# A cross term moved from ScalarE to two fused VectorE operations, and one-off work of a pipeline's fill handed to other engines

## Chip, cores and metric

The kernel runs on the 8 cores of one Trainium2 chip, the same program on each, on 16 of the 128 sequences. The metric is the device time of the slowest core in microseconds. All computation is in float32 (products of the experts in two float32r parts).

## What is computed

Two decoder layers over x (128 x 64 tokens x 128 features). Only the first layer matters here: attention with 16 heads of 8 features, a cross term, and a mixture of 8 experts with a shared one. Each sublayer takes the layer norm of the running x and adds its result to x:

```python
x = x + L0_attn(_layernorm(x), ...)          # softmax attention, 16 heads, bias from a mask
x = x + L0_xattn(_layernorm(x), ctx, ctx)    # the cross term
x = x + L0_ffn(_layernorm(x), ...)           # router, top 2 of 8 experts, shared expert

def L0_xattn(q, k, v):                       # r_t = 0.9 r_(t-1) + k_t * v_t
    return q * r
```

So the cross term is ((x - mean) * rstd) * r, added to x. The layer norm has no gain or offset here.

## The kernel before

A core holds 1024 tokens as NT = 8 tiles of 128 tokens; JT = 4 tiles make one half of 512. `first_layer` writes a list of instructions for each engine by hand. `at_ticks(eng, *stages)` walks through ticks 0, 1, 2, ...; a stage `(start, n, fn)` runs `fn(tick - start)` in n ticks from `start`, and within one tick the stages run in the order in which they stand in the list. Each engine runs its list in order, so what stands behind a waiting instruction waits too. Engines meet through semaphores.

In the fill, tile i passes through: `scores(i)` (TensorE, tick i, into one pair of banks), `shift(i)` (VectorE, tick i: a maximum, L759, and a subtraction, L762), `exponentials(i)` (ScalarE, tick i), `turn_weights(i)` (TensorE, tick i + 1), `evacuate_weights(i)` (ScalarE), `weigh_values(i)` (tick i + 2), `normalise(i)` (VectorE, tick i + 3), `turn_outputs(i)`, `evacuate_outputs(i)`, `project_outputs(i)`, and `residual(i)` (VectorE, tick i + 3), which adds the attention to x and ends with the statistics of the next norm (L138, L143). `scores(i + 1)` waits for `shifted_ready` of tile i.

The cross term of tile i then takes three engines. GpSimd inverts (`cross_invert`, tick i + 3): spread = variance + EPS (L152), rstd = spread to the power of -0.5 (L153), shift = -mean * rstd (L155). ScalarE applies it (`normalise_cross`, tick i + 4, L184). VectorE multiplies by r and adds to x (`cross(i)`, tick i + 5, L792 and L794), and takes the statistics of the expert norm. That one goes through `expert_invert` (GpSimd, tick i + 5), `normalise_front` (ScalarE, from tick 5), `turn_front` (TensorE, L591, from tick 6), `front` (ScalarE, L992 and L993) and `part_rows` (GpSimd, L418). `late(tick, fn)` runs tiles 0 to 4 in successive ticks, leaves one tick out, and goes on with tiles 5 to 7. `part_rows(3)` stands first in GpSimd's list of its tick, 6 + JT - 1 = 9.

GpSimd also works at `part_up` (L424, from tick 4), `bias_rows` (L411, ticks 2 and 5), and four `combine` steps (L443 to L451, ticks 2 to 5). The keys are spread by head over VectorE, ScalarE and GpSimd as `BY_DVE, BY_ACT, BY_POOL` say: for the first half 4, 1 and 3 heads, for the second 1, 4 and 3. The running sum r (`run_context`, a scan on VectorE, L779, ticks 0 and 1) waits for `square_context` (ScalarE, ticks 0 and 1), and is turned and copied to `rT` in ticks 2 and 3.

The experts begin in tick BODY = 10 with `hidden_products` (TensorE, L43 to L45). `hidden_products(0)` needs `front_low` of the first four tiles; in the list `gate_logits(0)` stands ahead of it, which needs `front_ready` of four tiles and `out_ready` of all eight. In ticks 8 and 9 TensorE runs filler products (`busy_after_scores`, L531).

Of the kernel before, what the change touches and what calls it, by code (L numbers as in the profile page):

```python
# [18 lines left out]
NT = TOK // TILE  # L19
# [99 lines left out]
def layer_norm(sb, sems, name, n, twice=False):  # L119
# [40 lines left out]

    def invert_first(pool):
# [25 lines left out]
    return set_up, measure, invert, apply, invert_first, shift_first  # L187


def first_layer(nc, io, kept, early):  # L190
# [4 lines left out]
    with phase(nc, "one") as (sb, ps, sem, sems, open_block):  # L195
# [72 lines left out]
        norm_set_up, norm_measure, norm_invert, norm_apply, norm_invert_first, norm_shift_first = layer_norm(sb, sems, "ln", JT)  # L268
        cross_set_up, cross_measure, cross_invert, cross_apply, *_ = layer_norm(sb, sems, "cln", 1)
# [16 lines left out]
            crossed_ready, multiplied, x2_ready = sems(  # L286
                "wide_ready", "brow_done", "brow_ready", "rows_biased", "squared", "r_ready", "r_done", "rT_ready", "ao_done",
                "aoT_ready", "y_done", "x1_ready", "crossed_ready", "multiplied", "x2_ready")
# [22 lines left out]
        BY_DVE, BY_ACT, BY_POOL = (range(0, 4), range(0, 1)), (range(4, 5), range(1, 5)), (range(5, HP), range(5, HP))  # L311
# [64 lines left out]
        def _(pool):  # L376
# [76 lines left out]
            def combine(k):  # L453
# [3 lines left out]
                for n, step_of in enumerate(COMBINED[k]):  # L457
                    if at + n:
# [4 lines left out]
            at_ticks(pool, (6 + JT - 1, 1, lambda _: part_rows(JT - 1)), (5, NT, lambda i: expert_invert(pool, i)),  # L463
                     (2, 1, lambda _: spread_keys(1)),
                     (3, NT, lambda i: cross_invert(pool, i)), *late(6, lambda i: i == JT - 1 or part_rows(i)),
# [5 lines left out]
        def _(pe):  # L471
# [193 lines left out]
            def ask(k):  # L665
# [10 lines left out]
                for hf in range(2):  # L676
                    n, at = 2 * k + hf, slice(hf * S, (hf + 1) * S)
                    for c in range(2):
# [17 lines left out]
                     (3, NT, project_outputs), (2, NT, weigh_values), *late(6, turn_front), (2, 2, turn_context),  # L696
# [8 lines left out]
        def _(dve):  # L705
# [50 lines left out]

            def shift(i):
# [23 lines left out]
            def residual(i):  # L781
# [4 lines left out]
                cross_measure(dve, row, i)  # L786

            def cross(i):
                mid = lambda t: crossed[:, t % 2, :]
                dve.wait_ge(crossed_ready, i + 1)  # L790
                dve.wait_ge(rT_ready, i // JT + 1)
                dve.tensor_tensor(mid(i), rT[:, i, :], mid(i), ALU.mult).then_inc(multiplied, 1)  # L792
                dve.wait_ge(multiplied, i + 1)
                dve.tensor_tensor(row(i), row(i), mid(i), ALU.add).then_inc(x2_ready, 1)  # L794
                dve.wait_ge(x2_ready, i + 1)
                expert_measure(dve, row, i)
# [79 lines left out]
            def queries_next(n):  # L876
# [20 lines left out]
            at_ticks(dve, (3, NT, normalise), *each(LOGITS[:1], route_scores), (BODY, 2 * EX, products), (5, NT, cross), (0, NT, shift),  # L897
                     (3, NT, residual),
                     (2, 1, lambda _: spread_keys(1)), (1, 1, bias_row), (0, 2, run_context),
# [7 lines left out]
        def _(act):  # L907
# [4 lines left out]

            def normalise_cross(i):

# [1228 lines left out]
```

## Time and profile before

| | |
|---|---|
| median of three timed runs | 384.3 us (382.38 to 419.5) |
| profiled execution | 382.57 us |
| its span, slowest core (core 2) | 380.8 us, cores 376.6 to 380.8 |
| TensorE busy | 339.4 us (89%) |
| VectorE busy | 263.0 us (69%) |
| ScalarE busy | 220.0 us (58%) |
| GpSimd busy | 162.0 us (43%) |

The span runs from a core's first to its last instruction; the run's time lies 1.77 us above the longest one. Busy shares are means over a fill, a stretch of experts and a second layer, which have different limits. The columns of the views are told where the rows stand.

### The profile page before, as it was taken

What the parts mean: (1) busy time and instruction counts of PE and PEld (TensorE: products, weight loads), DVE (VectorE), ACT (ScalarE), POOL (GpSimd) and SP (SyncE); (2) the same over time, 40 slices, a digit from 0 to 9 for tenths busy, and PEclk for the clock granted to TensorE, in tenths of its full rate; (3) what the DMA queues carried; (4) which work ended last, traced back from release to release, by engine and by line L of the source; (5) the groups of instructions that cost most, each with busy time, mean ns of one, the idle gap of its engine ahead of it and who ended that gap; (6) DMA issues with size and microseconds to landing.
All of it is one profiled execution on the core that took longest, in us unless ns stands there. A gap on an engine that the chain in (4) does not pass through costs nothing. (4 is left out here: it accounts for less than half of the span.)

```text
span 380.8 us, 9443 instructions; the slowest of 8 cores (376.6 to 380.8 us)
## 1 busy us (share of the span) xinstructions
PE 339.4 (89%) x3633; PEld 267.5 (70%) x3633; DVE 263.0 (69%) x588; ACT 220.0 (58%) x416; POOL 162.0 (43%) x238
## 2 busy tenths in 40 slices
PE   2878978988999999978899988889999999999994
PEld 0445656766887887554778776867676788988884
DVE  4666687569979887468995459678663468665554
ACT  4976746467797787846568655246756544222220
POOL 5423478643824445558566317629930220000000
PEclk9998988999999999999999999899999999999999
DMA  7700002130000000074000002000301010000000
GB/s 187 233 2 1 3 3 71 75 93 3 0 3 0 3 1 0 3 185 153 3 3 3 0 14 103 2 2 3 114 0 57 0 57 2 2 0 29 0 2 28
DMA packets 4669, 13.69 MB, mean 36 GB/s; under 512 B 1289, under 2 KB 1426, under 8 KB 4370
## 3 DMA queue, kind: packets, MB, share of 16 engines
q1 hardware_dynamic: 4626, 13.10, 11.5%
q8 instruction: 29, 0.48, 0.5%
q14 instruction: 14, 0.11, 0.1%
HBM read 12.57 MB, written 0.52 MB: 34 GB/s over the span
## 5 line engine op out<-in xcount | busy, mean ns | idle before, releaser
L1978 ACT ACTIVATE kept_qT<-two_bank 128x512 f32<-128x512 f32 x32 | 19.0, 598 | 45.5 <-PE two_bank L45 45.4
L1811 DVE TENSOR_TENSOR kept_qT<-two_bank,kept_qT 128x512 f32<-128x512 f32 x32 | 21.8, 690 | 21.8 <-PE two_bank L45 19.8
L436 POOL TENSOR_TENSOR kept_x<-one_key_memory,kept_x 128x512 f32<-128x512 f32 x19 | 25.5, 1340 | 26.1 <-ACT one_key_memory L1016 22.0
L43 PE MATMUL one_bank<-kept_xnT_high,one_up_high 128*128 128x512 f32 x72 | 29.6, 411 | 3.8 <-DVE one_key_memory L846 3.6
L846 DVE SCALAR_TENSOR_TENSOR one_key_memory<-one_bank,one_up_b,one_key_memory 128x512 f32<-128x512 f32 x36 | 26.1, 746 | 9.6 <-ACT one_key_memory L1016 9.4
L1638 PEld LDWEIGHTS two_bank<-two_key_memory,kept_qT 128*128 128x128 f32 x256 | 30.6, 192 | 1.4 <-issue 0.3
L1638 PE MATMUL two_bank<-two_key_memory,kept_qT 128*128 128x128 f32 x256 | 31.1, 275 | 0.2 <-DVE kept_x L1824 0.2
L1016 ACT ACTIVATE one_key_memory<-one_bank,one_up_b 128x512 f32<-128x512 f32 x36 | 24.4, 694 | 9.8 <-PE one_bank L45 8.7
L45 PE MATMUL one_bank<-kept_xnT_high,one_up_low 128*128 128x512 f32 x72 | 28.2, 392 | 0.0
L44 PE MATMUL one_bank<-kept_xnT_low,one_up_high 128*128 128x512 f32 x72 | 28.1, 391 | 0.0
L43 PE MATMUL two_bank<-kept_xnT_high,two_up_high 128*128 128x512 f32 x64 | 26.4, 413 | 0.1
L45 PE MATMUL two_bank<-kept_xnT_high,two_up_low 128*128 128x512 f32 x64 | 25.2, 394 | 0.0
L44 PE MATMUL two_bank<-kept_xnT_low,two_up_high 128*128 128x512 f32 x64 | 25.0, 391 | 0.0
L1038 ACT ACTIVATE one_key_memory<-one_bank,one_cw 128x128 f32<-128x128 f32 x64 | 18.2, 375 | 5.8 <-PE one_bank L647 5.6
L647 PEld LDWEIGHTS one_bank<-one_down_memory,one_key_memory 128*128 128x128 f32 x144 | 18.0, 191 | 2.5 <-issue 0.8
L1347 POOL TENSOR_TENSOR two_e<-two_e,two_inv 128x1024 f32<-128x1024 f32 x8 | 15.2, 1905 | 10.4 <-DVE two_inv L1751 10.4
L1340 POOL TENSOR_TENSOR two_scored<-two_scored,two_top 128x1024 f32<-128x1024 f32 x8 | 15.2, 1903 | 9.7 <-DVE two_top L1744 9.6
L1824 DVE SCALAR_TENSOR_TENSOR kept_x<-two_bank,two_cw,kept_x 128x128 f32<-128x128 f32 x64 | 17.9, 343 | 1.9 <-PE two_bank L1638 1.6
L1315 POOL TENSOR_TENSOR two_scored<-two_scored,two_top 128x1024 f32<-128x1024 f32 x8 | 15.2, 1904 | 8.8 <-DVE two_top L1681 8.6
L647 PE MATMUL one_bank<-one_down_memory,one_key_memory 128*128 128x128 f32 x144 | 19.0, 277 | 0.0
L43 PEld LDWEIGHTS one_bank<-kept_xnT_high,one_up_high 128*128 128x128 f32 x72 | 13.6, 188 | 7.4 <-issue 5.1
L1588 PEld LDWEIGHTS two_bank<-two_wout,two_oT_memory 128*64 128x64 f32 x256 | 13.9, 137 | 3.6 <-issue 3.3
(329 smaller groups left out, 921.6 us busy)
## 6 DMA issues: line engine op xcount, KB each, us to landing
one_up<-in_up SPq DMA_DIRECT2D x3, 768.0 KB, 7.8
two_ao_memory<-in_up SPq DMA_DIRECT2D x4, 512.0 KB, 4.3
two_wout<-in_xout SPq DMA_DIRECT2D x1, 1024.0 KB, 11.8
two_key_memory<-in_down SPq DMA_DIRECT2D x1, 1024.0 KB, 6.4
kept_latent_w<-in_latent_w SPq DMA_DIRECT2D x1, 576.0 KB, 8.1
one_down_memory<-in_down SPq DMA_DIRECT2D x1, 576.0 KB, 5.7
kept_x<-in_x SPq DMA_DIRECT2D x2, 256.0 KB, 5.2
one_r_memory<-in_ctxT SPq DMA_DIRECT2D x1, 512.0 KB, 8.4
```

What stands on the lines that cost most here:

```text
L43: pe.matmul(out, w_high, m_high, start=True, stop=False)
L44: pe.matmul(out, w_high, m_low, start=False, stop=False)
L45: return pe.matmul(out, w_low, m_high, start=False, stop=True)
L436: pool.tensor_tensor(rows, weighed[:, n % RING], rows, ALU.add).then_inc(added, 1)
L647: last = pe.matmul(bank[:, EXPERT_BANK + n % 2, at], hidden[:, m % R, at], down[:, y, :], start=True, stop=True)
L846: dve.scalar_tensor_tensor(out=prod[:, m % R, hf, :], in0=bank[:, H_BANK + 2 * hf + 1, :], scalar=up_b[:, ei, 2 * hf + 1:2 * hf + 2], in1= ...
L1016: act.activation(first[:, m % R, hf, :], bank[:, H_BANK + 2 * hf, :], ACT.Identity, bias=up_b[:, ei, 2 * hf:2 * hf + 1]).then_inc(first_re ...
L1038: last = act.activation(weighed[:, n % RING, j, :], product[:, j, :], ACT.Copy, scale=cw[:, s * JT + j, y:y + 1])
L1638: last = pe.matmul(bank[:, EXPERT_BANK + m % 2, at], hidden[:, m % RING, c, at], down[:, m % E, c, :], start=(c == 0), stop=(c == 1))
L1811: dve.tensor_tensor(hidden[:, m % RING, hf, :], bank[:, H_BANK + 2 * hf + 1, :], first[:, m % RING, hf, :], ALU.mult)\
L1824: last = dve.scalar_tensor_tensor(out=row(t), in0=bank[:, EXPERT_BANK + m % 2, j * P:(j + 1) * P], scalar=cw[:, t, ei:ei + 1], in1=row(t), ...
L1978: act.activation(first[:, m % RING, hf, :], bank[:, H_BANK + 2 * hf, :], ACT.Silu).then_inc(first_ready, 1)
```

## The change

The cross term: `cross_invert` becomes `invert_only` (spread and power, no shift). `residual(i)` on VectorE goes on with `centre`: (x - mean) * r, one fused operation that waits for the moments and for `rT`. `cross(i)` becomes `add_scaled`: centred * rstd + x, one fused operation that waits for GpSimd's rstd. `normalise_cross` on ScalarE, its semaphore and the separate product are gone.

The ticks: `cross` and `expert_invert` move from i + 5 to i + 4, `normalise_front` from 5 to 4, and `turn_front`, `front` and `part_rows` from 6 to 5 (`part_rows(3)` from 9 to 8). BODY stays at 10.

The one-off work: of the second half's key spreads ScalarE keeps 1 of 4 and GpSimd has 6 instead of 3. `values(1)` goes to VectorE, tick 0. `run_context` moves to ticks 1 and 2. On ScalarE `square_context` stands behind `exponentials` in its tick.

```diff
+    def invert_only(pool, i):
+        at = slice(i * n, (i + 1) * n)
+        start, then = chain_of(pool, inverting, 1, apart_pool)
+        start(i)
+        pool.wait_ge(moments_done, i + 1)
+        apart(pool, apart_pool)
+        then(pool.tensor_scalar(spread[:, at], moments[:, at, 1], 1.0, EPS, ALU.mult, ALU.add))
+        pool.tensor_tensor(rstd[:, at], spread[:, at], power[:, :], ALU.pow).then_inc(shift_done, 1)
+
+    def centre(dve, out, row, by, i, done):
+
+        dve.wait_ge(moments_done, i + 1)
+        dve.scalar_tensor_tensor(out=out, in0=row, scalar=moments[:, i, 0:1], in1=by, op0=ALU.subtract, op1=ALU.mult).then_inc(done, 1)
+
+    def add_scaled(dve, row, centred, i, done):
+
+        dve.wait_ge(shift_done, i + 1)
+        dve.scalar_tensor_tensor(out=row, in0=centred, scalar=rstd[:, i:i + 1], in1=row, op0=ALU.mult, op1=ALU.add).then_inc(done, 1)
...
-        BY_DVE, BY_ACT, BY_POOL = (range(0, 4), range(0, 1)), (range(4, 5), range(1, 5)), (range(5, HP), range(5, HP))
+        BY_DVE, BY_ACT, BY_POOL = (range(0, 4), range(0, 1)), (range(4, 5), range(1, 2)), (range(5, HP), range(2, HP))
...
-            at_ticks(pool, (6 + JT - 1, 1, lambda _: part_rows(JT - 1)), (5, NT, lambda i: expert_invert(pool, i)),
+            at_ticks(pool, (5 + JT - 1, 1, lambda _: part_rows(JT - 1)), (4, NT, lambda i: expert_invert(pool, i)),
                      (2, 1, lambda _: spread_keys(1)),
-                     (3, NT, lambda i: cross_invert(pool, i)), *late(6, lambda i: i == JT - 1 or part_rows(i)),
+                     (3, NT, lambda i: cross_invert(pool, i)), *late(5, lambda i: i == JT - 1 or part_rows(i)),
...
-                     (3, NT, project_outputs), (2, NT, weigh_values), *late(6, turn_front), (2, 2, turn_context),
+                     (3, NT, project_outputs), (2, NT, weigh_values), *late(5, turn_front), (2, 2, turn_context),
...
+            def values(s):
+                dve.wait_ge(cleared, 2)
+                dve.wait_ge(v_done, s + 1)
+                for c in range(2):
+                    into, products = values_of(s, c)
+                    last = dve.tensor_copy(into, products)
+                last.then_inc(values_ready, 1)
...
                 cross_measure(dve, row, i)
+                dve.wait_ge(rT_ready, i // JT + 1)
+                cross_centre(dve, crossed[:, i % 2, :], row(i), rT[:, i, :], i, multiplied)
 
             def cross(i):
-                mid = lambda t: crossed[:, t % 2, :]
-                dve.wait_ge(crossed_ready, i + 1)
-                dve.wait_ge(rT_ready, i // JT + 1)
-                dve.tensor_tensor(mid(i), rT[:, i, :], mid(i), ALU.mult).then_inc(multiplied, 1)
                 dve.wait_ge(multiplied, i + 1)
-                dve.tensor_tensor(row(i), row(i), mid(i), ALU.add).then_inc(x2_ready, 1)
+                cross_add(dve, row(i), crossed[:, i % 2, :], i, x2_ready)
...
-            at_ticks(dve, (3, NT, normalise), *each(LOGITS[:1], route_scores), (BODY, 2 * EX, products), (5, NT, cross), (0, NT, shift),
+            at_ticks(dve, (3, NT, normalise), *each(LOGITS[:1], route_scores), (BODY, 2 * EX, products), (4, NT, cross), (0, NT, shift),
                      (3, NT, residual),
-                     (2, 1, lambda _: spread_keys(1)), (1, 1, bias_row), (0, 2, run_context),
+                     (2, 1, lambda _: spread_keys(1)), (1, 1, bias_row), (1, 2, run_context), (0, 1, lambda _: values(1)),
...
-                     (0, 1, lambda _: keys(1)), (0, 1, lambda _: [values(s) for s in range(2)]),
-                     (0, 2, square_context), (3, NT, evacuate_outputs), (1, NT, evacuate_weights), (1, 1, lambda _: queries(1)),
-                     (0, NT, exponentials), (2, 1, lambda _: spread_keys(1)), (2, 2, evacuate_context), *late(6, front),
-                     (3, UP_RING, part_up), (BODY + 1, EX - UP_RING, lambda k: part_up(UP_RING + k)), (4, NT, normalise_cross),
-                     *late(5, normalise_front), *each(LOGITS[1:], lambda _: route_exponentials(1), 1), *each(MIX, evacuate_mix),
+                     (0, 1, lambda _: keys(1)), (0, 1, lambda _: values(0)),
+                     (3, NT, evacuate_outputs), (1, NT, evacuate_weights), (1, 1, lambda _: queries(1)),
+                     (0, NT, exponentials), (0, 2, square_context), (2, 1, lambda _: spread_keys(1)), (2, 2, evacuate_context), *late(5, front),
+                     (3, UP_RING, part_up), (BODY + 1, EX - UP_RING, lambda k: part_up(UP_RING + k)),
+                     *late(4, normalise_front), *each(LOGITS[1:], lambda _: route_exponentials(1), 1), *each(MIX, evacuate_mix),
```

## Rows read from the trace of the kernel before

**Rows 1.** Cores: span from first to last instruction, mean granted TensorE clock.
```profile
core 2: 380.8 us, clock 0.982
...
core 6: 380.2 us, clock 0.990
```

**Rows 2.** Busy time by stretch, core 0: length, then each engine, PEclk, DMA.
```profile
62.00:73.00 11.00, 9.65 (x105) 7.87 (x106) 6.16 (x24) 6.58 (x17) 8.80 (x20) 1.00 0.36 127
...
90.00:230.00 140.00, 129.69 (x1718) 103.64 (x1717) 107.58 (x219) 100.10 (x209) 75.33 (x97) 1.00 0.10 32
```

**Rows 3.** The same view, core 2, after its last scores.
```profile
64.00:75.00 11.00, 10.21 (x102) 8.08 (x100) 6.25 (x21) 6.05 (x17) 7.69 (x18) 0.87 0.39 127
```

**Rows 4.** Timeline, VectorE, core 0: start us, us, line, tile; idle before.
```profile
55.13 1.23 DVE L762 TENSOR_TENSOR early_scored<-one_bank,one_top 128x1024 f32<-128x1024 f32 x1
...
57.03 0.18 DVE L143 BATCH_NORM_AGGREGATE one_cln_moments<-one_cln_stats 128x2 f32<-128x6 f32 x1
...
58.72 0.29 DVE L792 TENSOR_TENSOR one_r_memory<-one_rT,one_r_memory 128x128 f32<-128x128 f32 x1 [1.04 <-ACT one_r_memory L184]
...
59.04 0.29 DVE L794 TENSOR_TENSOR kept_x<-kept_x,one_r_memory 128x128 f32<-128x128 f32 x1
...
59.91 1.19 DVE L759 TENSOR_REDUCE one_top<-one_bank 128x16 f32<-128x1024 f32 x1
...
61.13 1.22 DVE L762 TENSOR_TENSOR early_scored<-one_bank,one_top 128x1024 f32<-128x1024 f32 x1
```

**Rows 5.** Timeline, GpSimd, core 0, first inversion of the cross term.
```profile
39.24 0.19 POOL L152 TENSOR_SCALAR one_cln_spread<-one_cln_moments 128x1 f32<-128x1 f32 x1 [6.60 <-DVE one_cln_moments L143]
...
39.51 0.56 POOL L153 TENSOR_TENSOR one_cln_rstd<-one_cln_spread,one_cln_power 128x1 f32<-128x1 f32 x1
...
40.39 0.73 POOL L444 TENSOR_TENSOR kept_sums<-kept_sums 128x256 f32<-128x256 f32 x1
```

**Rows 6.** Timeline, ticks 0 to 3, core 0: ScalarE, TensorE, then VectorE.
```profile
22.12 2.60 ACT L940 ACTIVATE early_vblock<-one_bank 64x512 f32<-64x512 f32 x4 [0.46 <-PE one_bank L502]
...
23.89 0.73 PE L525 MATMUL one_bank<-one_mask_parts,kept_same 128*128 128x512 f32 x2
...
25.41 1.22 DVE L779 TENSOR_TENSOR_SCAN one_r_memory<-one_decay,one_r_memory 128x512 f32<-128x512 f32 x1 [2.81 <-ACT one_r_memory L978]
...
27.78 1.22 DVE L762 TENSOR_TENSOR early_scored<-one_bank,one_top 128x1024 f32<-128x1024 f32 x1
...
36.43 1.22 DVE L762 TENSOR_TENSOR early_scored<-one_bank,one_top 128x1024 f32<-128x1024 f32 x1
```

**Rows 7.** Timeline, core 0: ScalarE in tick 2, TensorE waiting in tick 3.
```profile
34.32 2.54 ACT L946 ACTIVATE one_key_memory<-one_down_memory,one_project_w 128x512 f32<-128x512 f32 x4
...
37.56 0.49 PE L582 MATMUL one_bank<-one_project_w,early_angle_memory 128*128 128x128 f32 x2 [1.45 <-ACT early_angle_memory L987]
```

**Rows 8.** Timeline, GpSimd and VectorE at once, core 0, then a GpSimd row.
```profile
46.21 1.27 POOL L424 TENSOR_TENSOR one_up_low<-one_up,one_up_high 128x512 fp32r<-128x512 f32 x1
...
46.23 1.40 DVE L794 TENSOR_TENSOR kept_x<-kept_x,one_r_memory 128x128 f32<-128x128 f32 x1
...
64.80 0.51 POOL L418 TENSOR_TENSOR kept_xnT_low<-kept_xnT,kept_xnT_high 128x128 fp32r<-128x128 f32 x1
```

**Rows 9.** Timeline, GpSimd, core 0, the long steps of tick 5.
```profile
53.06 1.37 POOL L411 TENSOR_TENSOR kept_x<-kept_x,one_brow 128x512 f32<-128x512 f32 x1
...
55.62 2.38 POOL L451 TENSOR_TENSOR kept_latent_w<-kept_latent_w 128x1024 f32<-128x1024 f32 x1
```

**Rows 10.** Timeline, TensorE, core 0: turn_front in tick 8, first expert product.
```profile
66.74 0.33 PE L591 MATMUL one_bank<-one_project_w,one_r_memory 128*128 128x128 f32 x1
...
72.76 0.48 PE L43 MATMUL one_bank<-kept_xnT_high,one_up_high 128*128 128x512 f32 x1
```

**Rows 11.** Timeline, TensorE, first expert product of core 2 and core 6.
```profile
75.32 0.48 PE L43 MATMUL one_bank<-kept_xnT_high,one_up_high 128*128 128x512 f32 x1
...
76.19 0.48 PE L43 MATMUL one_bank<-kept_xnT_high,one_up_high 128*128 128x512 f32 x1
```

More of the change, by code:

```diff
@@ L185, in apply @@
         last.then_inc(done, 1)
-    return set_up, measure, invert, apply, invert_first, shift_first
+    return set_up, measure, invert, apply, invert_first, shift_first, invert_only, centre, add_scaled
 def first_layer(nc, io, kept, early):
@@ L266, in first_layer @@
         o_ps = bank[:, O_BANK, 0:HP * 2 * W].rearrange("p (h w) -> p h w", w=W)
-        norm_set_up, norm_measure, norm_invert, norm_apply, norm_invert_first, norm_shift_first = layer_norm(sb, sems, "ln", JT)
-        cross_set_up, cross_measure, cross_invert, cross_apply, *_ = layer_norm(sb, sems, "cln", 1)
+        norm_set_up, norm_measure, norm_invert, norm_apply, norm_invert_first, norm_shift_first, *_ = layer_norm(sb, sems, "ln", JT)
+        cross_set_up, cross_measure, _, _, _, _, cross_invert, cross_centre, cross_add = layer_norm(sb, sems, "cln", 1)
         expert_set_up, expert_measure, expert_invert, expert_apply, *_ = layer_norm(sb, sems, "eln", 1)
@@ L285, in first_layer @@
         wide_ready, brow_done, brow_ready, rows_biased, squared, r_ready, r_done, rT_ready, ao_done, aoT_ready, y_done, x1_ready, \
-            crossed_ready, multiplied, x2_ready = sems(
+            multiplied, x2_ready = sems(
                 "wide_ready", "brow_done", "brow_ready", "rows_biased", "squared", "r_ready", "r_done", "rT_ready", "ao_done",
-                "aoT_ready", "y_done", "x1_ready", "crossed_ready", "multiplied", "x2_ready")
+                "aoT_ready", "y_done", "x1_ready", "multiplied", "x2_ready")
         rows_ready, front_done, front_high, front_ready, front_low, logits_done, route, exped, cw_set, cw_ready, c_done, c_ready = sems(
@@ L911, in normalise @@
                 norm_apply(act, lambda t: xn0[:, t, :], row, s, xn_ready, of=range(JT) if s else range(BY_VECTOR.start))
-            def normalise_cross(i):
-                wait(act, x2_ready, i - 1)
-                cross_apply(act, lambda t: crossed[:, t % 2, :], row, i, crossed_ready)
             def normalise_front(i):
```

## The prediction

> **What bounds the kernel now.** I read the cores first: core 2 has the longest span, core 6 is 0.6 us behind it, and core 2 shows a lower mean clock [rows 1]. Then I read the stretches. From the experts on, TensorE is busy for 129.69 of 140 us and every other engine is clearly below it [rows 2]: a microsecond saved before the first expert product moves everything after it, and nothing saved behind it on another engine counts. On core 2 the distance from the first expert product (75.32) to the end of its span is 380.8 - 75.32 = 305.5 us, on core 6 380.2 - 76.19 = 304.0 us [rows 1, 11]. So the question is when the first `hidden_products` starts. The page's own time of the run is 382.57 us, 1.77 us over the span of its slowest core; the median of the three timed runs is 384.3, 1.7 above the profiled run. I sum against 382.57.
>
> I work on core 0, whose rows show the full level of the clock (2.4 GHz) after the last scores, 1.00 against 0.87 on core 2 [rows 2, 3]. Cores 0 and 2 differ by 75.32 - 72.76 = 2.56 us at the first expert product [rows 10, 11]. That is what the low level (1.2 GHz) costs in the fill.
>
> The fill (ticks 0 to 9) is a loop between two engines: `scores(i+1)` on TensorE needs `shifted_ready(i)` from VectorE, and there is one bank pair for the scores. I write S(i) for the end of `shift(i)`. S(6) = 55.13 + 1.23 = 56.36, S(7) = 61.13 + 1.22 = 62.35: a cycle of 5.99 us [rows 4]. Between them VectorE waits 1.04 us in front of L792, for ScalarE's `normalise_cross`. This is the wait that the change takes away. From S(7) to the first expert product are 72.76 - 62.35 = 10.4 us [rows 4, 10].
>
> **The cycle after the change.** VectorE's moments of the cross norm are there at 57.03 + 0.18 = 57.21, S + 0.85 [rows 4]. GpSimd starts 0.21 us after moments (39.03 to 39.24 in the first inversion) and its power ends at 39.51 + 0.56 = 40.07, 1.04 after them; the third operation (`shift`) falls away [rows 5]. With 0.03 to wake VectorE, `rstd` is usable at S + 1.92. Meanwhile VectorE does `centre` (a two-input operation like L792, about 0.3, and some 0.15 for the wait on its own moments) and `normalise`, which fit into those 1.07 us. `add_scaled` takes the place of L794, and from L794 to the next L759 are 59.91 - 59.04 = 0.87 us [rows 4]. The shift itself is 61.13 + 1.22 - 59.91 = 2.44. Cycle: 1.92 + 0.87 + 2.44 = 5.23 us instead of 5.99, if nothing else is late. I cost the fused forms like the unfused ones: from 0.29 (L792) up to the wait-free 0.3 or so of L794. Seven of them at 0.05 more would be 0.35 us.
>
> **What comes up against it.** `rstd` now comes from GpSimd straight before GpSimd's next long operation on two SBUF tiles. The trace has this meeting: L424 ran 46.21 to 47.48, L794 began 0.02 us later and took 1.40 instead of 0.29 [rows 8, 4]. So a two-input VectorE operation that starts just behind a GpSimd one waits it out: it costs about the GpSimd operation less 0.16. After an inversion GpSimd goes on at once (L444 at 40.39 behind L155), VectorE wakes some 0.03 later, so GpSimd wins the race. What follows `cross_invert` in GpSimd's list: tick 3 `combine` (0.73), tick 4 `part_up` (1.27), ticks 5 to 7 `part_rows` (0.46 to 0.51), tick 8 `part_up` again [rows 5, 8]. Costs at `add_scaled`: 0.57, 1.1, 0.27 each, 1.1; the other bound is nothing.
>
> The Trainium skill (SBUF — State Buffer, Who interferes with whom) says that a VectorE instruction with two SBUF inputs contends with a GpSimd instruction that reads SBUF, and that whoever issues first holds the port for the whole instruction. This trace agrees, with 1.40 against 0.29 [rows 8, 4]. By that rule `add_scaled` pays wherever GpSimd is first; without it the sum below would be 3.1 us lower.
>
> **Ticks 0 to 3.** Today VectorE idles 2.81 us in tick 0 for `square_context`, which stands behind four copies of `values` (2.60 us), although `scores(1)` are complete at 23.89 + 0.73 = 24.62 [rows 6]. After: two of the copies go to VectorE in that gap (0.65 each by ScalarE's rows, say 1.4 in all, done by 24.5), the scan goes to tick 1. `shift(1)` starts at 24.7 and S(1) = 27.2, instead of 27.78 + 1.22 = 29.0: 1.8 us earlier. I do not carry all of it to S(3): `turn_weights(1)` now waits for `exponentials(1)`, behind `queries(1)`, and the scans fill ticks 1 and 2. Between S(3) = 35.85 (all kept) and 37.65 (none) [rows 6] I take 36.4. In tick 2 ScalarE's four spreads (2.54 us) become one; TensorE's 1.45 us wait for `evacuate_outputs` in tick 3 goes with them [rows 7], so `scores(4)` no longer start late. GpSimd takes the three spreads behind its own of tick 2, where it has nothing to do before `bias_rows(0)`. At most they last 1.27 us each, as L424 on a tile of that size [rows 8]; even 3.8 us would only push `bias_rows(0)`, which `residual(0)` needs no earlier than S(3). I cost them at nothing.
>
> From there each S adds 5.23 and its block: S(4) = 36.4 + 5.8 = 42.2; S(5) = 42.2 + 6.3 = 48.5; S(6) = 48.5 + 5.5 = 54.0. In tick 4 a cross term stands where none stood before.
>
> **GpSimd is late once.** In tick 5 it runs behind `cross_invert(2)` (done at S(5) + 1.9): `part_rows` 0.46, a yield to `add_scaled` 0.15, `bias_rows(1)` 1.37, `part_up` 1.27, `combine` 2.38 [rows 8, 9], then `expert_invert(2)` 1.25 with its gap and `cross_invert(3)` 0.85 [rows 5]. That ends at S(5) + 9.7 = 58.2. Today the cross term of that tile is needed one tick later; after the change VectorE wants it at S(6) + 1.9 = 55.9 and waits 2.3 us. S(7) = 58.2 + 0.03 + 0.27 + 0.87 + 2.44 = 61.8, only 0.55 before today's 62.35.
>
> **Ticks 8 and 9.** `part_rows(3)` stands first in tick 8 of GpSimd's list (tick 9 today). It needs the front that TensorE turns at the end of tick 8: 66.74 today, S(7) + 4.4 [rows 10]; turned and copied at about S(7) + 5.25 (0.33 for the turn and about 0.5 for the copies, an estimate from operations of that size). Behind it wait `expert_invert(4)` and `cross_invert(5)`: 5.25 + 0.5 + 1.25 + 0.9 = S(7) + 7.9. Then `add_scaled(5)` behind `part_up(4)`: 1.40, done + 9.3; statistics 0.55; `residual(6)` with its moments 0.9, `centre` 0.3, `normalise(7)` 0.6; then `gate_logits`, which needs all eight outputs, 0.9. Sum: first expert product at S(7) + 12.6, where today it is + 10.4. The front that comes a tick earlier gains nothing, because `gate_logits` waits for `normalise(7)`, still in tick 10.
>
> First expert product: 61.8 + 12.6 = 74.4 against 72.76, 1.6 us later. In ticks 10 and 11 the cross term is 0.3 shorter and `centre(7)` is 0.45 longer; the product at 72.76 sees neither, and I take -0.2 with bounds 0.3 either way. DMAs: none is added; the one load tied to a moved step waits for `part_up(2)`, which comes earlier. Like for like +1.4: span of core 6 381.6, of core 2 between 380.8 + 1.4 = 382.2 and 2.56 less. I take 381.7; with 1.77, **383.4 us**.
>
> **Rivals.**
> - *Race won by VectorE.* No block anywhere: S(5) = 46.9, GpSimd's queue still ends at S(5) + 9.5, S(7) = 59.8, first product S(7) + 11.5 = 71.3: 1.5 less than today, with the body 1.7: 380.9. For it: a gap of only 0.02 to 0.08 us decides. Against: all of L794's meetings went GpSimd's way.
> - *The change does what it says* and GpSimd's queue is never late: five cycles of 5.23, S(7) = 57.3, then 10.4 as today: 5 us less, 377.4. Against: GpSimd's 9.7 us of listed work in two cycles of 5.2.
> - *Slower: the low clock level in ticks 2 and 8 on the slowest core.* TensorE now pauses over 2 us before S(7) and again for `cross(5)`; core 2 lost 2.56 us by two such drops. Place: the turns and the filler behind the last scores, which head the chain to the front(3). If both come on the core that sets the time, 383.4 + 2.6 = 386.0. It decides once the first expert product of the slowest core lies behind 77.5.
>
> **How the numbers follow.** Forecast 0.58, race won 0.16, as meant 0.08, low clock 0.18. The range 380.0 to 387.0 holds the forecast, the first and the third rival and leaves out the second with some tails. Two per cent are 7.7 us, about what a measurement of this kernel can tell from no change; no case reaches that. Faster 0.02, same 0.94, slower 0.04.
>
> **What would show it.** S(1) 1.8 us earlier; L946 once, not four times, in tick 2; the VectorE wait on ScalarE in front of the cross term gone; `add_scaled` at 1.4 us in ticks 5 and 9 and 0.55 in ticks 6 to 8; a VectorE wait on GpSimd of over 2 us before the last shift and over 1.5 us in tick 9. I am wrong if `add_scaled` stays at 0.3 throughout, or if the last inversions come within 1.1 us of their moments.

## The result, and the profile after

| | before | after |
|---|---|---|
| median | 382.88 us, 6 runs | 387.0 us, 6 runs |
| ratio | | 1.0108, 95% interval 1.008 to 1.0137 |
| profiled execution | 382.57 us | 386.11 us |
| spans of the cores | 376.6 to 380.8 us, mean 378.9 | 382.0 to 384.3 us, mean 383.2 |

The change makes the kernel 1.1% slower, 4.1 us by the medians. Forecast were 0.8 us (0.2%), and the median lies on the upper edge of the range of 380.0 to 387.0. The ratios leave out executions in a slower state (one half of the chip at a lower clock and over 1% longer, or over 1.5% above the kernel's fastest), which the medians keep. All eight cores have become slower in the profiled execution, at clocks of 0.968 to 0.982, where before had 0.982 to 0.995. The cores view after:

```profile
core 0: 383.7 us, clock 0.973
...
core 4: 384.3 us, clock 0.968
core 5: 384.3 us, clock 0.968
```

I cut each core's span of the profiled execution at four events of its timelines: S(0), S(7), the start of the first `hidden_products` (H0) and of the seventh (H6). Means over the eight cores, in us; every kernel tried further down has its line here, so that it can be read beside the others.

| kernel | start to S(0) | S(0) to S(7) | S(7) to H0 | H0 to H6 | H6 to end | mean span | ratio to before (95%) |
|---|---|---|---|---|---|---|---|
| before | 23.3 | 40.4 | 10.8 | 27.9 | 276.5 | 378.9 | |
| after | 22.7 | 38.8 | 15.5 | 29.8 | 276.3 | 383.2 | 1.0108 (1.008 to 1.0137) |
| rows_later | 23.0 | 38.8 | 12.6 | 27.8 | 276.4 | 378.7 | 1.0089 (1.0056 to 1.0123) |
| heads_later | 23.0 | 37.1 | 13.3 | 30.1 | 277.0 | 380.6 | 1.0048 (1.0027 to 1.0069) |
| both_later | 23.0 | 37.1 | 10.9 | 28.7 | 276.6 | 376.2 | 0.9951 (0.9926 to 0.9976) |
| up_first | 23.1 | 37.9 | 15.9 | 30.1 | 276.4 | 383.4 | 1.0137 (1.0082 to 1.0192) |
| all_fixed | 23.2 | 36.1 | 11.1 | 28.7 | 276.4 | 375.5 | 0.9907 (0.9873 to 0.994) |
| filler | 23.0 | 38.8 | 12.9 | 27.8 | 279.7 | 382.2 | 1.0122 (1.0098 to 1.0145) |
| filler_narrow | 23.2 | 38.8 | 18.4 | 29.5 | 279.7 | 389.6 | 1.0321 (1.0264 to 1.0378) |
| ticks_back | 23.1 | 34.2 | 10.8 | 27.8 | 276.4 | 372.4 | 0.9811 (0.9791 to 0.983) |
| ticks_back2 (the same again) | 23.1 | 34.2 | 10.9 | 27.8 | 276.4 | 372.5 | 0.9849 (0.9811 to 0.9887) |
| best | 23.2 | 33.5 | 11.5 | 29.3 | 276.2 | 373.6 | 0.9872 (0.9817 to 0.9926) |
| fused_only | 23.1 | 37.5 | 10.6 | 28.1 | 276.2 | 375.5 | 0.9917 (0.9882 to 0.9953) |
| shares_only | 23.1 | 37.7 | 11.5 | 27.8 | 277.1 | 377.3 | 1.0016 (0.9952 to 1.008) |

The ticks up to S(7) are 1.6 us shorter after the change. Then 4.7 us are lost between S(7) and the first expert product, and 1.9 more in the first six `hidden_products`. Behind that the two kernels are alike.

First the part that was gained and how it was limited, on core 0. ScalarE in tick 2, one spread where [rows 7] had four:

```profile
32.32 0.71 ACT L966 ACTIVATE one_key_memory<-one_down_memory,one_project_w 128x512 f32<-128x512 f32 x1
```

VectorE, the same core (start us, us, line, tile; idle before): the two copies of `values`, S(1), five of the `add_scaled` (L178), one `centre` (L173), the last shift:

```profile
22.93 1.40 DVE L781 COPY early_vblock<-one_bank 64x512 f32<-64x512 f32 x2 [0.48 <-PE one_bank L521]
...
25.78 1.22 DVE L789 TENSOR_TENSOR early_scored<-one_bank,one_top 128x1024 f32<-128x1024 f32 x1
...
38.12 0.73 DVE L178 SCALAR_TENSOR_TENSOR kept_x<-one_r_memory,one_cln_rstd,kept_x 128x128 f32<-128x128 f32 x1 [0.31 <-POOL one_cln_rstd L168]
...
43.96 1.29 DVE L178 SCALAR_TENSOR_TENSOR kept_x<-one_r_memory,one_cln_rstd,kept_x 128x128 f32<-128x128 f32 x1 [0.29 <-POOL one_cln_rstd L168]
...
54.82 0.86 DVE L173 SCALAR_TENSOR_TENSOR one_r_memory<-kept_x,one_cln_moments,one_rT 128x128 f32<-128x128 f32 x1
...
57.81 0.47 DVE L178 SCALAR_TENSOR_TENSOR kept_x<-one_r_memory,one_cln_rstd,kept_x 128x128 f32<-128x128 f32 x1 [1.64 <-POOL one_cln_rstd L168]
...
60.07 1.22 DVE L789 TENSOR_TENSOR early_scored<-one_bank,one_top 128x1024 f32<-128x1024 f32 x1
...
63.39 0.47 DVE L178 SCALAR_TENSOR_TENSOR kept_x<-one_r_memory,one_cln_rstd,kept_x 128x128 f32<-128x128 f32 x1 [0.29 <-POOL one_cln_rstd L168]
...
71.17 1.27 DVE L178 SCALAR_TENSOR_TENSOR kept_x<-one_r_memory,one_cln_rstd,kept_x 128x128 f32<-128x128 f32 x1 [2.77 <-POOL one_cln_rstd L168]
```

S(1) = 25.78 + 1.22 = 27.0 where [rows 6] had 29.0, and S(7) = 60.07 + 1.22 = 61.3. The wait for ScalarE in front of the cross term [rows 4] is gone. In its place stand waits for GpSimd of 1.64 and 2.77 us, and additions of 0.73, 1.29 and 1.27 us. The other `add_scaled` up to tick 9 take 0.47, the two behind it 0.35, the time of a free one. GpSimd, the same core:

```profile
43.83 1.28 POOL L443 TENSOR_TENSOR one_up_low<-one_up,one_up_high 128x512 fp32r<-128x512 f32 x1
...
53.16 2.37 POOL L470 TENSOR_TENSOR kept_latent_w<-kept_latent_w 128x1024 f32<-128x1024 f32 x1
...
57.16 0.55 POOL L168 TENSOR_TENSOR one_cln_rstd<-one_cln_spread,one_cln_power 128x1 f32<-128x1 f32 x1
...
68.43 0.46 POOL L437 TENSOR_TENSOR kept_xnT_low<-kept_xnT,kept_xnT_high 128x128 fp32r<-128x128 f32 x1 [3.44 <-ACT kept_xnT L1013]
...
70.52 0.55 POOL L168 TENSOR_TENSOR one_cln_rstd<-one_cln_spread,one_cln_power 128x1 f32<-128x1 f32 x1
71.03 1.27 POOL L443 TENSOR_TENSOR one_up_low<-one_up,one_up_high 128x512 fp32r<-128x512 f32 x1
```

`part_up` (L443) starts at 43.83 and lasts 1.28; the addition starts 0.13 us behind it and lasts 1.29, as the meeting in [rows 8] did. The `combine` at 53.16 holds `centre` (0.86 instead of 0.35) and makes `cross_invert(3)` late: its power ends at 57.16 + 0.55. At 68.43 `part_rows(3)` has kept GpSimd idle for 3.44 us, and the inversion that `add_scaled(5)` wants is done at 71.07.

TensorE on core 0 has the rest of it:

```profile
61.35 2.07 PE L550 MATMUL one_bank<-kept_same 128*128 128x512 f32 x4 [1.95 <-DVE early_scored L789]
63.22 1.91 PE L563 MATMUL one_bank<-one_project_w,early_e 128*128 128x128 f32 x8
...
67.44 0.33 PE L610 MATMUL one_bank<-one_project_w,one_r_memory 128*128 128x128 f32 x1
...
70.97 0.49 PE L601 MATMUL one_bank<-one_project_w,early_angle_memory 128*128 128x128 f32 x2 [1.24 <-ACT early_angle_memory L1007]
...
75.06 1.84 PE L620 MATMUL one_bank<-one_gate,kept_xnT 128*128 128x8 f32 x8 [1.00 <-DVE early_angle_memory L796]
76.75 0.77 PE L43 MATMUL one_bank<-kept_xnT_high,one_up_high 128*128 128x512 f32 x1
```

It pauses 1.95 us before the first filler behind the last scores. That filler (4 products, 2.07 us; 1.20 on core 0 of before), `turn_weights(7)` (1.91 us, 1.09 before), `gate_logits` (1.84 us) and the first expert product (0.77 us, 0.48 in [rows 10]) then run at the low level. The front is turned at 67.44, S(7) + 6.1. Two more pauses, 1.24 and 1.00 us, stand ahead of the expert products. By stretches, with the PEclk third from the end:

```profile
62.00:73.00 11.00, 9.40 (x94) 7.53 (x93) 5.13 (x16) 4.63 (x14) 6.00 (x11) 0.80 0.24 90
73.00:90.00 17.00, 13.96 (x53) 10.66 (x53) 9.75 (x34) 7.46 (x16) 5.19 (x12) 0.80 0.15 53
90.00:230.00 140.00, 128.92 (x1597) 103.12 (x1597) 106.10 (x225) 98.65 (x206) 71.16 (x92) 1.00 0.08 24
```

PEclk is 0.80 in both stretches, where core 0 of before had 1.00 from 62 to 73 us [rows 2]; from 90 to 230 us it is 1.00 in both kernels. A mean of 0.80 lies between the two levels: the low one held for part of each stretch. From 62 to 73 us the eight cores have 0.50 to 0.88 now; before, six had 1.00, and cores 2 and 3 had 0.84. The pauses are not the same on every core. The one behind the last scores is 1.95 us on five cores and 0.92 to 1.07 on three. Cores 4, 5 and 7, with PEclk 0.50 to 0.53 here, have no pause of a microsecond in tick 9: all their work is slower. VectorE's two waits for GpSimd are on all eight, 1.6 and 2.8 to 3.2 us.

### The profile page after: what moved, and what is told of

It is laid out like the page before. It is cut to its first block and busy times, and to the rows that moved or that the text cites. A ratio compares the mean times of both kernels' runs of the same rounds, so it can differ in the third digit from the quotient of the medians.

```text
span 384.3 us, 9429 instructions; the slowest of 8 cores (382.0 to 384.3 us)
## 1 busy us (share of the span) xinstructions
PE 343.5 (89%) x3633; PEld 269.4 (70%) x3633; DVE 265.2 (69%) x590; ACT 214.2 (56%) x403; POOL 161.4 (42%) x233
## 5 line engine op out<-in xcount | busy, mean ns | idle before, releaser
L455 POOL TENSOR_TENSOR kept_x<-one_key_memory,kept_x 128x512 f32<-128x512 f32 x19 | 25.0, 1314 | 28.7 <-ACT one_key_memory L1036 24.2
L43 PE MATMUL one_bank<-kept_xnT_high,one_up_high 128*128 128x512 f32 x72 | 30.4, 422 | 4.0 <-DVE one_key_memory L871 3.7
L44 PE MATMUL one_bank<-kept_xnT_low,one_up_high 128*128 128x512 f32 x72 | 28.9, 401 | 0.0
L550 PE MATMUL one_bank<-kept_same 128*128 128x512 f32 x40 | 15.0, 508 | 2.0 <-DVE early_scored L789 2.0
```

Of the source, the lines that this page charges most:

```text
L43: pe.matmul(out, w_high, m_high, start=True, stop=False)
L44: pe.matmul(out, w_high, m_low, start=False, stop=False)
L455: pool.tensor_tensor(rows, weighed[:, n % RING], rows, ALU.add).then_inc(added, 1)
```

## The experiments

**Is it GpSimd's queue?** Two edits, alone and together.

```diff
 rows_later
-at_ticks(pool, (5 + JT - 1, 1, lambda _: part_rows(JT - 1)), ...
+at_ticks(pool, (6 + JT - 1, 1, lambda _: part_rows(JT - 1)), ...
 heads_later
-(COMBINE, len(COMBINED), combine))
+(COMBINE, len(COMBINED) - 1, combine), (BODY + 1, 1, lambda _: combine(3)))
```

> The changed kernel with one entry of GpSimd's list put back: part_rows(3) stands first in tick 9 again, not in tick 8, so that expert_invert(4) and cross_invert(5) no longer wait behind it. Theory A (GpSimd's queue is late, TensorE pauses, and the pause brings the low clock level): on core 0 the VectorE wait of 2.77 us in front of add_scaled(5) falls under 0.5 us, the first expert product comes from 76.75 to 73 to 74, and the ratio to the kernel before falls from 1.011 to 1.000 to 1.004. Theory B (the added VectorE work in the fill, centre and the blocked add_scaled, is what costs; the queue is covered by other waits): the wait falls, but the first product moves by less than 1 us and the ratio stays at 1.008 or more.

Measured 386.42 us, ratio 1.0089. VectorE, core 1, the addition that had waited 2.77 us:

```profile
69.44 1.30 DVE L178 SCALAR_TENSOR_TENSOR kept_x<-one_r_memory,one_cln_rstd,kept_x 128x128 f32<-128x128 f32 x1 [0.29 <-POOL one_cln_rstd L168]
```

The wait is 0.3 us or nothing on every core, the mean first product comes 2.9 us earlier against S(7), and the six `hidden_products` behind it take 2.0 less. The mean span falls by 4.5 us in the profiled execution and by 3.9 over the executions compared. The ratio is all the same the one of Theory B, and the first product of core 0 comes at 75.59 and not at 73 to 74. The pause behind the last scores is still there, 1.96 us on five cores, and from 60 to 75 us all cores show the low level for a part: PEclk 0.78 to 0.89 on six, 0.66 on core 0 and 0.55 on core 5 (first product 76.56, span 381.8; the other seven end at 377.4 to 379.4). The profiled execution is the fastest of six, 383.59 us. In the five others the mean of the cores is 378.9 to 379.8 us and the slowest core 382.8 to 385.5, and the time is the slowest core's.

> The changed kernel with the longest combine step (the 2.37 us addition to the heads) moved from tick 5 to tick 11 of GpSimd's list. Theory A: cross_invert(3) comes right behind its moments, the VectorE wait of 1.64 us in front of add_scaled(3) falls to 0.3, S(7) on core 0 comes from 61.29 to 59.9, TensorE's pause before it falls from 1.95 to about 0.6 us; ratio 1.003 to 1.008 (1.35 us for certain, up to 3 us if the clock then stays at its full level in tick 8). Theory B: the same shift of S(7), but nothing more than 1.4 us, 1.007. If the queue did not matter, 1.011.

Measured 384.43 us, 1.0048. S(7) comes 1.7 us earlier (37.1 against 38.8), the wait of 1.64 is 0.3, the one in tick 9 stays. On core 1 the filler and the turns behind S(7) now run at the full level (1.18 and 1.04 us), but the pauses of tick 9 are there (1.24 and 1.38 us), and the low level comes with `gate_logits`. So it does on cores 2, 5 and 6 (PEclk 0.77 from 70 to 85 us) and, for less, on core 7 (0.89). Cores 0, 3 and 4 have the same two pauses, 1.24 and 1.37 us, and PEclk 1.00 from 70 to 85 us: the same pause does not bring the low level each time, and no run here shows what decides.

> The changed kernel with both of the things that hold up GpSimd's queue put back: the row sums of the last tile to their later tick, and the fourth combine to tick 11. Theory (fronts a tick up cost through GpSimd's queue and the port): VectorE's waits of 1.64 and 2.77 us for the inversion both go to 0.3, S(7) 59.7 as with the combine moved alone, first product 71.5 to 72.5 on most cores, which is 1 us ahead of before; blocked additions (1.29 us in tick 4) stay. Time 0.995 to 1.001 of before. Rival (the early front costs through ScalarE and TensorE, the queue is incidental): S(7) 59.7 but first product still at 73.5 or later and the time 1.003 or more.

Measured 379.94 us, 0.9951, clocks 0.985 to 1.000. TensorE, core 0, and its stretch from 60 to 85 us:

```profile
70.35 0.48 PE L43 MATMUL one_bank<-kept_xnT_high,one_up_high 128*128 128x512 f32 x1
...
60.00:85.00 25.00, 20.91 (x154) 16.06 (x152) 17.59 (x62) 14.30 (x33) 12.96 (x28) 1.00 0.30 85
```

Together they give 7.0 us of mean span, about the sum of what they give alone (4.5 and 2.6). From S(7) to H0 are 10.9 us, what before takes. Seven cores have PEclk 1.00 from 60 to 85 us. So GpSimd's late queue is what made the changed kernel slower than before; the low level went with it. The first product came even earlier than expected, at 70.3 on four cores, though the wait in tick 9 is 0.7 to 0.9 us on six cores and not 0.3. H0 to H6 take 28.7 us in each of the three kernels that move the `combine` to tick 11, on cores without the low level, and 27.8 in `rows_later`: the move costs 0.9 us there.

**Is the low level an effect of the pauses, and what does it cost?** The first kernel adds 18 filler products of 512 columns (8 before `turn_weights(7)`, 4 in tick 8, 6 in tick 9); the second adds 18 of 8 columns in the same places.

```diff
+            def busy_before_last_turn():
+                pe.wait_ge(pt_ready, NT - 1)
+                stay_busy(PT_BANK, 8)
...
+(NT - 1, 1, lambda _: busy_before_last_turn()), (NT, 1, lambda _: stay_busy(S_BANK, 4)), (BODY - 1, 1, lambda _: stay_busy(S_BANK, 6))
```

> The changed kernel with more filler products on TensorE and nothing else: 8 behind the last turn of tick 7, 4 in tick 8, 6 at the end of tick 9, in its pauses. They do no useful work. Theory A: the pauses are what brings the low level; with them filled the products of ticks 8 to 10 run at the full level, turn_weights(7) in 1.05 instead of 1.91 us, gate_logits in 0.95 instead of 1.84, and 2 to 3.5 us come back: ratio 1.002 to 1.006. Rival C (the level falls for another reason, and the filler only delays the turns): no gain or a loss, ratio 1.011 or more.

> The changed kernel with as many filler products as the variant that had 18 more in TensorE's pauses of ticks 7 to 9, in the same places, but 8 columns wide instead of 512: the instructions are there, the work isn't. If the width did it (TensorE busy through the pauses keeps the full clock level): first products at the low level again, at 76 to 78 on core 0. If the loss of 2 to 5 us at the start of the second layer in that variant came from the 18 added instructions, it is here too: from the seventh hidden product to the end 278 us or more, with a pause of over 1 us inside the products of line 1284; if it came from the work or its heat, it is gone: 276.0 to 277.6.

The wide ones measured 387.38 us, 1.0122, the narrow ones 394.92 us, 1.0321: the first is what rival C had said, and neither is a gain. The trace tells two things apart. With the wide ones every core runs 62 to 76 us at the full level; core 4:

```profile
62.00:76.00 14.00, 13.27 (x122) 10.53 (x121) 7.33 (x25) 5.84 (x16) 9.48 (x18) 1.00 0.18 73
```

Its first product starts at 74.00 (S(7) + 12.7, as on four others; three have 13.1 to 13.2), and H0 to H6 are 27.8. With the narrow ones, core 0:

```profile
62.00:70.00 8.00, 6.97 (x49) 5.81 (x50) 4.43 (x16) 3.48 (x7) 2.57 (x5) 0.50 0.50 174
70.00:80.00 10.00, 9.63 (x57) 7.69 (x55) 3.71 (x10) 2.18 (x7) 6.73 (x14) 0.50 0.01 2
80.00:90.00 10.00, 9.63 (x37) 7.98 (x37) 3.21 (x9) 2.87 (x6) 0.29 (x1) 0.71 0.02 3
```

Now the low level (PEclk 0.50) holds throughout 62 to 80 us, and the first product comes at 82.29, later than the expected 76 to 78. The instructions are the same in number and place, only the columns differ, so it is TensorE's work in these pauses that keeps the full level, and its want that lets it fall. Against the wide ones the narrow ones cost 18.4 - 12.9 = 5.5 us up to H0 and 1.7 behind it. That is more than the pauses cost in the kernel with nothing added: six cores have 19.7 us from S(7) to H0, and cores 3 and 7 have 14.4 and 14.6, less than the 15.5 of that kernel. Why six are worse than with nothing added is open. Against the kernel with nothing added, the wide ones save 2.6 + 2.0 = 4.6 us of mean fill.

None of it reaches the end, because both lose some 3.4 us behind H6. Rows of TensorE in the wide variant, core 4 (its last column is the idle time before and what ended it):

```profile
164.85 1.15 PE L1279 MATMUL two_bank<-kept_keys,kept_qT 64*64 64x64 f32 x61 [0.48 <-DVE two_scored L1704]
167.35 0.33 PE L1279 MATMUL two_bank<-kept_keys,kept_qT 64*64 64x64 f32 x3 [1.35 <-issue]
```

TensorE stands still for 1.35 us in the middle of 64 products, after the 61st, waiting for nothing that the profile shows. On the eight cores this pause is 1.4 to 3.2 us, 1.95 in the mean. Cores 0, 2 and 5, with the longest, also show PEclk 0.78 to 0.89 from 160 to 175 us and end 281.0 to 282.2 us behind H6. The narrow variant has the same pause on all eight cores, 0.9 to 2.7 us (waits of core 5):

```profile
PE two_bank L1284 <- issue: 2.7, 1, 2.7
```

Before has no such pause and after one of 0.2 us on one core. 18 products more ahead of it bring it, with 8 columns as with 512; why it stands there was not tried. Filler is therefore no free repair of a pause.

**Is the shared port the reason for the long additions?**

```diff
-(2, 1, lambda _: spread_keys(1)),
+(2, 1, lambda _: spread_keys(1)), (4, UP_RING, part_up),
...
-(4, UP_RING, part_up), (BODY + 2, ...
+(BODY + 2, ...
```

> The changed kernel with the copies part_up ahead of the cross inversion in GpSimd's ticks, so that none of them reads the scratchpad while VectorE adds the scaled row. Theory (the addition is held by the shared port while GpSimd copies): the two additions of 1.29 and 1.27 us fall to 0.35 to 0.47, each at the price of an inversion that comes up to 1.3 us later, unless the copy runs while VectorE is at something else; S(4) 41.0 instead of 41.9, S(7) 60.3 instead of 61.3 at best, time 1.005 to 1.009. Rival (the long additions come from something else, such as the write into the row): they stay at 1.29 us.

Measured 386.83 us, 1.0137 (1.0082 to 1.0192), slower than the expected 1.005 to 1.009. VectorE, core 1:

```profile
44.29 0.35 DVE L178 SCALAR_TENSOR_TENSOR kept_x<-one_r_memory,one_cln_rstd,kept_x 128x128 f32<-128x128 f32 x1 [0.29 <-POOL one_cln_rstd L168]
...
57.19 0.47 DVE L178 SCALAR_TENSOR_TENSOR kept_x<-one_r_memory,one_cln_rstd,kept_x 128x128 f32<-128x128 f32 x1 [2.13 <-POOL one_cln_rstd L168]
...
71.31 0.35 DVE L178 SCALAR_TENSOR_TENSOR kept_x<-one_r_memory,one_cln_rstd,kept_x 128x128 f32<-128x128 f32 x1 [4.00 <-POOL one_cln_rstd L168]
```

The additions that took 1.29 and 1.27 take 0.35, so it was the copies that held them. But each inversion now stands behind a copy, and where the queue is late the waits grow to 2.13 and 4.00 us. S(7) gains 0.9, S(7) to H0 loses 0.4. The additions are put right and the time is not.

> The changed kernel with everything on GpSimd's queue put right: last row sums and fourth combine later, and the copies part_up ahead of the cross inversion. Theory (what is left of the loss is the additions held by the port, and the copies no longer meet them): the addition of 1.29 us in tick 4 falls to 0.35, S(7) 58.6 (59.5 with the other two alone), first product 69.5, time 0.990 to 0.994 of before, still behind the variant with the ticks back because one more cross term of 0.8 us stands ahead of S(7) and every addition waits 0.3 us for its inversion. Rival (the queue becomes late again because each inversion now stands behind a copy of 1.27 us): waits of 0.5 us or more in front of the additions of ticks 7 to 9, S(7) 59.5 or later, time 0.995 or more.

Measured 379.17 us, 0.9907, as expected. With the queue on time up to S(7), the free additions are worth another 1.0 us to S(7) (36.1 against 37.1). A wait of 1.82 us came back in tick 9 on seven cores, of which the rival had spoken, but it costs little: S(7) to H0 is 0.2 longer, and S(7) kept its gain.

**What are the parts of the change worth?** `ticks_back` keeps the fused form and the shares and puts every tick back where it was before; `fused_only` is that without the one-off shares; `shares_only` is the kernel before with the shares.

```diff
 ticks_back, against after
-(4, NT, lambda i: expert_invert(pool, i)) ... late(5, part_rows) ... (5 + JT - 1, 1, part_rows(JT - 1))
+(5, NT, lambda i: expert_invert(pool, i)) ... late(6, part_rows) ... (6 + JT - 1, 1, part_rows(JT - 1))
-late(5, turn_front) ... (4, NT, cross) ... late(5, front), late(4, normalise_front)
+late(6, turn_front) ... (5, NT, cross) ... late(6, front), late(5, normalise_front)
```

> The changed kernel with the ticks as before (cross and expert_invert at i + 5, normalise_front from 5, the front from 6, part_rows(3) in tick 9), keeping the fused operations and the new shares of the one-off work. Theory A: GpSimd's inversions again have a whole tick, no VectorE wait on GpSimd over 0.3 us; the 1.3 us gained by S(3) and the removed waits on ScalarE reach the experts: ratio 0.988 to 0.996, faster than both. Theory B (the fused form itself costs): 1.000 or more.

Measured 375.58 us, 0.9811, better than the expected 0.988 to 0.996. VectorE, core 1:

```profile
42.61 0.34 DVE L178 SCALAR_TENSOR_TENSOR kept_x<-one_r_memory,one_cln_rstd,kept_x 128x128 f32<-128x128 f32 x1
...
47.69 0.34 DVE L178 SCALAR_TENSOR_TENSOR kept_x<-one_r_memory,one_cln_rstd,kept_x 128x128 f32<-128x128 f32 x1
...
52.02 1.12 DVE L173 SCALAR_TENSOR_TENSOR one_r_memory<-kept_x,one_cln_moments,one_rT 128x128 f32<-128x128 f32 x1
...
53.55 0.34 DVE L178 SCALAR_TENSOR_TENSOR kept_x<-one_r_memory,one_cln_rstd,kept_x 128x128 f32<-128x128 f32 x1
...
55.69 1.23 DVE L789 TENSOR_TENSOR early_scored<-one_bank,one_top 128x1024 f32<-128x1024 f32 x1
```

No `add_scaled` waits for its inversion or is held: all take 0.34. S(7) is 56.9. A tick between `cross_invert` and `cross` is slack for GpSimd; the change took it away. One `centre` is held for 1.12 us by the `combine`.

> The variant with the ticks back once more, on the chip of the others here: 0.981 of before again (0.979 to 0.983) if that gain belongs to the kernel; first products at 67.2 to 69.4 and all clocks above 0.99.

Measured 0.9849, with an interval of 0.9811 to 0.9887 that holds the first value: a little above the expected range, first products at 67.0 to 70.1, clocks 0.991 to 0.999. The gain is the kernel's, between 1.5 and 1.9%.

> The kernel before with the fused cross term alone: ticks and one-off shares as before. In the trace of before VectorE waits some 0.7 to 1.0 us for ScalarE's normalise_cross in each of five ticks, and the operations that it fuses take 0.3 us each. Theory (the fused form is a gain in the ticks as before, and the fronts a tick up are what costs): ticks 4 to 7 take 4.7 to 5.9 us each as in the variant with the ticks back, S(3) stays near 37.6, S(7) comes near 58.5 (62.4 before), the first product near 69 to 70, and the time is 0.98 to 0.99 of before. Rival (the one-off shares carried the gain of that variant): S(7) 60.5 or later, the ratio 0.993 to 1.00.

Measured 379.61 us, 0.9917: S(0) to S(7) 2.9 us shorter than before, S(7) of core 0 at 59.6, the first product at 70.1 to 70.3 on three cores. That is a little less than the theory had and more than the rival.

> The kernel before with the one-off shares alone: spreads shared out anew, values(1) on VectorE, running context in ticks 1 and 2, squares of the context behind the exponentials. Theory: S(3) comes 1.3 us earlier (37.6 to about 36.2), ticks 4 to 7 stay as long as in before, the first product comes 1.3 us earlier, and the time is 0.995 to 0.998 of before. Rival (the shares carried the gain of the variant with the ticks back): S(7) below 59, ratio 0.985 or less. If the two halves add up, the product of this ratio and that of the fused form alone is 0.981, that variant's.

Measured 1.0016, with an interval that holds no change and either sign. The trace shows the gain to S(7), 2.7 us. 0.7 of it are lost again before H0 and 0.6 behind H6. What is left is 1.6 us in the mean span, less than the slowest core varies (378.1 to 383.5 us over the executions compared, with means of 376.2 to 377.4). The product of the two ratios is 0.993, above both values of `ticks_back`, but the interval of `shares_only` is too wide to tell from it whether the halves add up; in S(0) to S(7) they do roughly: 40.4 - 2.9 - 2.7 = 34.8 against 34.2.

**A version that is better still?** `ticks_back` with the fourth `combine` in tick 8.

> The variant with the ticks back (fused form and shares kept), and the fourth combine moved from tick 5 to the end of tick 8, where GpSimd sits idle for 1.7 us. In that variant the combine's addition of 2.37 us holds VectorE's centre operation of tick 6 (1.12 us instead of 0.35) and makes the expert inversion late, for which ScalarE waits 1.29 us. Theory: the centre operation falls to 0.35 us, S(7) comes 0.8 us earlier, 56.1, and the first product 0.5 to 0.8 us earlier, 66.5; time 0.5 us below that variant, 0.979 to 0.981 of before. Rival: in tick 8 it holds VectorE's centre operation there and makes the last row sums late, so that nothing is left: first product 67.2 or later.

Measured 0.9872 from two executions, beside 0.9849 for `ticks_back` on the same chip: no gain, and first products at 67.4 to 69.4, as the rival had said. S(7) came 0.7 earlier as expected, but in tick 8 the `combine` holds `centre` for longer (core 1):

```profile
65.07 1.54 DVE L173 SCALAR_TENSOR_TENSOR one_r_memory<-kept_x,one_cln_moments,one_rT 128x128 f32<-128x128 f32 x1
```

and with that `gate_logits` waits for VectorE, and the first expert products fall to the low level on seven cores (TensorE, core 2; 0.58 and, behind it, 0.63 us for one instead of 0.48 and 0.39):

```profile
66.56 1.03 PE L620 MATMUL one_bank<-one_gate,kept_xnT 128*128 128x8 f32 x8 [1.04 <-DVE early_angle_memory L796]
67.45 0.58 PE L43 MATMUL one_bank<-kept_xnT_high,one_up_high 128*128 128x512 f32 x1
67.82 0.63 PE L44 MATMUL one_bank<-kept_xnT_low,one_up_high 128*128 128x512 f32 x1
```

Core 1 has the same pause, 1.03 us, and stays at the full level; the PEclk of cores 1 and 2:

```profile
64.00:76.00 12.00, 10.60 (x79) 8.51 (x79) 7.47 (x22) 4.33 (x11) 7.18 (x13) 1.00 0.18 55
...
64.00:76.00 12.00, 10.59 (x55) 8.29 (x52) 6.14 (x16) 3.96 (x10) 5.79 (x10) 0.86 0.10 28
```

Where the low level came behind the pause it cost 1.6 us in H0 to H6 (29.3 to 29.4 on six cores, 30.5 on one, 27.7 on core 1). That it comes behind this pause on seven cores and not on the eighth is open, as in `heads_later`. `ticks_back` is the best kernel found.

## Why the prediction was wrong, point by point

- **The ticks up to S(7): right.** S(1) forecast 27.2, measured 27.0; S(3) 36.4 and 36.0; S(4) 42.2 and 41.9; S(5) 48.5 and 48.3; S(6) 54.0 and 53.9; S(7) 61.8 and 61.3.
- **Race for the port: right.** GpSimd won each meeting at `add_scaled`. Forecast block at `add_scaled` 0.57, 1.1, 0.27, 0.27, 1.1; measured over the 0.35 of a free one 0.38, 0.94, 0.12, 0.12 and 0.92 (and 0.12 for the one at 63.39). The rival in which VectorE wins fell with it, and `up_first` shows that the copies are the cause. The Trainium skill (SBUF — State Buffer, Who interferes with whom), by which the instruction that issues first holds the port throughout, agrees with 1.29 against 0.35 us. One argument against that rival was misread: "all of L794's meetings went GpSimd's way". On core 0 of before, one L794 began 0.06 us ahead of GpSimd's L411 (53.06, [rows 9]) and was not held:

```profile
53.00 0.29 DVE L794 TENSOR_TENSOR kept_x<-kept_x,one_r_memory 128x128 f32<-128x128 f32 x1
```

- **GpSimd is late once: right in place, a little high in the wait.** Forecast 2.3 us of wait in tick 7, measured 1.64, and 0.51 more as a held `centre`, which I had not listed.
- **Tick 9: right in kind.** Forecast more than 1.5 us of wait, measured 2.77; `rows_later` confirms `part_rows(3)` as the cause. At the full level S(7) to H0 is 12.7 us on five cores of `filler` and on core 4 of `heads_later`, which has that wait, PEclk 1.00 from 62 to 85 us and nothing added; forecast 12.6.
- **The clock: here it failed.** The sum took core 0 "whose rows show the full level" and carried that level over: "First expert product: 74.4", body -0.2, "Like for like +1.4". Measured were 76.75 on core 0 and 76.0 to 78.3 on all, and H0 to H6 longer by 1.9 instead of shorter. I had written that TensorE would pause over 2 us before S(7) and again for `cross(5)`, and priced that only as a rival, on the one slowest core; in the sum the term stood at nothing. With the new order the waits for GpSimd came on every core, and the low level behind S(7) on every core too (PEclk 0.50 to 0.88 from 62 to 73 us). On top of the full-level time it cost 15.5 - 12.9 = 2.6 us up to H0 and 2.0 behind it. By stretches, the forecast had -0.6 us up to S(7), +2.2 from there to H0 and -0.2 in the body; measured as means over the cores were -2.2 (0.6 of it before S(0)), +4.7 and +1.9. (The last step of the sum is also a little off: 381.7 + 1.77 is 383.5.)
- **The third rival is what came in, in part by luck.** It put the time at 386.0 and said that it decides once the slowest first product lies behind 77.5: that was 78.33, and cores 4 and 5, which end last, have 77.92 and 78.05. The profiled execution took 386.11. But it had the low level in ticks 2 and 8 of one core. From 20 to 40 us all eight cores show PEclk 1.00, and behind S(7) all eight show the low level, up to the first `hidden_products` and on seven cores beyond. It also left out the stretch behind H0, 2.4 us on cores 4 and 5. That its errors cancel to 0.1 us is luck; that the slowest core loses by the clock behind S(7) was foreseen.
- **"As meant" fell for the stated reason.** Without the late queue (`both_later`) the ratio is 0.9951, and with the slack tick too 0.9811 and 0.9849, both below that rival's 377.4 / 382.57 = 0.986. Fusing and sharing gave 1.5 to 1.9%; moving the cross term and the fronts a tick up cost all of it and 1.1% more.

## What to carry to other kernels

A tick between a producer on a loaded engine and its consumer is slack: count the producer's whole queue, in order, before taking it away. Where a change puts a wait before TensorE's work, price the low clock level on every core as part of the sum, for the work behind the pause too (here pauses of 0.9 to 1.95 us, one to three to a core, cost 4.6 us in the mean). It is a risk and no certainty: behind the same pause one core fell to the low level and another did not. And with a time that the slowest of eight cores sets, look at the mean over cores as well: `rows_later` gave 3.9 us of mean span and 0.6 us of time.

## What the hardware showed unexpectedly

- 18 short products more in TensorE's stream brought a pause of 0.9 to 2.7 us on every core some 90 us later, waiting for nothing that the profile shows; the same with wide products (1.4 to 3.2 us). The cause is open.
- Pauses of the same length and place are followed by the low level on some cores and not on others of one execution (`heads_later`: 1.24 and 1.37 us, low on five cores, not on three; `best`: 1.03 us, low on seven, not on one).
- Behind H6 the cores of one kernel fall into two groups, at about 276 and at 277.1 to 277.9 us. In `heads_later` cores 0, 3 and 4 have 276.0 to 276.1 and the other five 277.6 to 277.7. In all twelve profiles without added filler, the cores of the slower group, and only they, show PEclk 0.94 from 230 to 260 us, where the others have 1.00: one short stretch at the low level costs them some 1.5 us.
- With the short products added the low level held longer on core 0 (PEclk 0.50 for 18 us) than with nothing added (0.80 there). Six of the eight cores are so, from S(7) to H0 19.7 us against 15.5.
